# Eight weight rows to a partition: a new layout of the contraction index in a gather, FFN and residual kernel

## The chip, the cores and the metric

The kernel runs on one core of one Trainium2 chip. The metric is device time in microseconds (us) of one execution; the median of three runs of the kernel before is 582.98 us (581.53 to 585.49).

## The reference

`x` is 128 x 64 x 1024 in fp32 (batch, channel, position). Each batch picks one of 16 tables of 64 x 64 by its index and mixes its channels with it; the result goes through a 1024 x 1024 layer whose weights are int8, scaled by column in fp16; bias and `x` are added.

```python
def cond(x, condition, weights):          # weights: 16 x 64 x 64
    W = weights[condition]
    return jnp.einsum('bct,bcd->bdt', x, W)

def ffn(x, w_q, scale, bias):             # w_q: int8, 1024 x 1024
    w = w_q.astype(jnp.float16) * scale[None, :]
    return jnp.einsum('bsi,io->bso', x, w) + bias

out = x + ffn(cond(x, itok, cond_weights), w_q, scale, bias)
```

## The kernel before, in words

The kernel takes the two products in the other order: first g = x @ w over the 1024 positions, then the 64 x 64 mix of channels. Two batches make a pair of 128 rows, so there are 64 pairs. TensorE needs the contraction index, the position, on the partitions, so x has to be transposed: for each pair SyncE loads x in four quarters of 32 rows into `xq`, each with a group of 256 positions on each of the four blocks of 32 partitions (1 KB runs), and VectorE's block transpose (L352) turns the 32 x 32 blocks into `xt`, eight tiles `k` of 128 positions x 128 rows. Which position stands on which partition of which tile is free, as long as the weights are laid out alike: here partition 32 g + t of tile k holds position 256 g + 32 k + t. The weights come as eight transfers of 128 KB, tile k each, with 1 KB to a partition (L193).

To keep fp32 accuracy ScalarE takes a rounded high part `xt_hi` of `xt` (L280) and GpSimd the rest, `xt_lo` (L240). TensorE multiplies both with `w`: 2 x 8 matmuls of 128x512 into each half of `g_ps` (L431). ScalarE and VectorE split `g_ps` into high and low parts again, in `gg` (L293, L358), and four matmuls with the picked table (`cw`) give `o_ps` (L458). ScalarE copies one half of the rows to `low` (L341), VectorE adds (L422, `both`), and GpSimd adds `x` plus bias (L271, L262), which SyncE stores (L228). `x` is loaded once more for that, as `res` (L190, 4 KB rows).

All DMAs are issued by SyncE, in program order: the scale, `WQ_FIRST` weight transfers, the four quarters of pair 0, the other weight transfers, the quarters of pair 1, the indices, the table (two), the bias, the first `res`, the quarters of pairs 2 and 3; then, period by period, the quarters of four pairs ahead, the next `res`, and the store of two pairs back.

In the head, ScalarE widens the weight tiles to fp16 in order of k, each when its transfer has landed (L301); VectorE scales them (L367; GpSimd does tile 1, L246) and widens them to `w` (L374; ScalarE does tiles 3 and 5, L310). Into VectorE's order are put the two half transposes of pair 0, after tiles 0 and 1 (L380), and the whole transpose of pair 1, after tile 5 (`SECOND_TURN`). TensorE goes through pair 0 by tiles as they come: both halves for k = 0 to 3, then k = 4 to 7 of the first half, then of the second (`first_stage2`).

In the steady state each engine has one period to a pair. VectorE's order is: low part of the pair before, second half; transpose of two pairs ahead; low part of this pair, first half; the sums of the pair before. TensorE's is: first half of `g_ps`, the four `o_ps` matmuls of the pair before, second half.

Of the kernel before, what the change touches and what calls it, by code (L numbers as in the profile page):

```python
# [5 lines left out]
def cond_ffn_residual(  # L6
# [35 lines left out]
    Q = 32  # L42
    NQ = P // Q
    B, C, T = x.shape
    _, S, D = cond_w.shape
    O = bias.shape[0]
    BP = P // C
    PAIRS = B // BP
    KT = T // P
# [6 lines left out]
    GP = HALVES * BP  # L56
    DMA = 16
    WARM = 16
    WQ_FIRST = 3
    POOL_SCALES = [1]  # L60
    DVE_SCALES = [k for k in range(KT) if k not in POOL_SCALES]
    FIRST_HIGH = [2, 3]
# [6 lines left out]
    KH = KT // 2  # L69

    x_pairs = x.rearrange("(n b) c t -> n (b c) t", b=BP)
    out_pairs = out.rearrange("(n b) d o -> n (b d) o", b=BP)
    wq_tiles = w_q_words.rearrange("(g k t) o -> k g t o", g=NQ, t=Q)

    def rows(b):
        return slice(b * C, (b + 1) * C)

    def cols(h):
        return slice(h * NH, (h + 1) * NH)

    def exists(pair):

        return 0 <= pair < PAIRS if isinstance(pair, int) else True

    def at_least(eng, semaphore, value):

        if not isinstance(value, int) or value > 0:
            eng.wait_ge(semaphore, value)

    ctx = ExitStack()  # L90
    with ctx:  # L91
        def sb(name, shape, dt):
            return ctx.enter_context(nc.sbuf_tensor(name, shape, dt))
# [4 lines left out]
        def sem(name):  # L98
            return ctx.enter_context(nc.semaphore(name))
# [5 lines left out]
        wq_words = sb("wq_words", [P, KT, O // 4], int32)  # L105
# [8 lines left out]
        xq = [sb(f"xq{s}", [P, NQ, TQ], fp32) for s in range(SLOTS)]  # L114
# [13 lines left out]
        s_table = sem("table_loaded")  # L128
        s_scale = sem("scale_loaded")
        s_bias = sem("bias_loaded")  # L130
        s_wq = [sem(f"wq_loaded{k}") for k in range(KT)]
        s_wq16 = sem("wq16_ready")
        s_w16 = sem("w16_by_dve_ready")
        s_w16_pool = sem("w16_by_pool_ready")
# [8 lines left out]
        s_xt = sem("xt_ready")  # L143
# [19 lines left out]
        def rounds(eng, period, extra):  # L163


            def one(r):
                for s in range(SLOTS):
                    period(r * SLOTS + s, s, r)

            one(0)  # L170
            with eng.Fori(1, ROUNDS - 1) as r:
                one(r)
            one(ROUNDS - 1)
            for s in range(extra):
                period(PAIRS + s, s, ROUNDS)

        @block.sync
        def _(sp):
            def pair_of(ap, pair):
                return ap[pair, :, :] if isinstance(pair, int) else (  # L180
                    ap[bass.ds(pair, 1), :, :].rearrange("a p t -> (a p) t"))

            def load_quarters(pair, s):
                for q in range(NQ):
                    sp.dma_start(xq[s][:, q, :],  # L185
                                 pair_of(x_pairs, pair)[q * Q:(q + 1) * Q, :].rearrange("c (g t) -> g c t", g=NQ)
                                 ).then_inc(s_xq[s], DMA)

            def load_x(pair, s):
                sp.dma_start(res[s][:, :], pair_of(x_pairs, pair)).then_inc(s_x[s], DMA)  # L190

            def load_wq(k):
                sp.dma_start(wq_words[:, k, :], wq_tiles[k, :, :, :]).then_inc(s_wq[k], DMA)  # L193

            sp.dma_start(scale_bc[:, :], scale.rearrange("(a o) -> a o", a=1).to_broadcast([P, O])
                         ).then_inc(s_scale, DMA)
            for k in range(WQ_FIRST):
                load_wq(k)
            load_quarters(0, 0)
            for k in range(WQ_FIRST, KT):  # L200
                load_wq(k)
            load_quarters(1, 1)
            sp.dma_start(cond_sb[:, :], cond.rearrange("(a b) -> a b", a=1)).then_inc(s_cond, DMA)
            for b in range(BP):
                sp.dma_start(table[rows(b), :, :], cond_w).then_inc(s_table, DMA)
            sp.dma_start(bias_bc[:, :], bias.rearrange("(a o) -> a o", a=1).to_broadcast([P, O])
                         ).then_inc(s_bias, DMA)
            load_x(0, 0)
            for s in range(2, SLOTS):
                load_quarters(s, s)  # L210

            def period(pair, s, r):
                if exists(pair + SLOTS):
                    sp.wait_ge(s_xt, pair + 1)
                    load_quarters(pair + SLOTS, s)
                if exists(pair + 1):
                    t = (s + 1) % SLOTS
                    at_least(sp, s_out[t], DMA * (r + (s + 1) // SLOTS))
                    load_x(pair + 1, t)
                if isinstance(pair, int) and pair - 2 == LAST:  # L220
                    sp.wait_ge(s_res, PAIRS)
                    sp.dma_start(out_pairs[LAST, :, cols(0)], res[LAST % SLOTS][:, cols(0)]).then_inc(s_last_out, DMA)
                    sp.wait_ge(s_last_res, BP)
                    sp.dma_start(out_pairs[LAST, :, cols(1)], res[LAST % SLOTS][:, cols(1)]).then_inc(s_last_out, DMA)
                elif exists(pair - 2):
                    t = (s - 2) % SLOTS
                    sp.wait_ge(s_res, pair - 1)
                    sp.dma_start(pair_of(out_pairs, pair - 2), res[t][:, :]).then_inc(s_out[t], DMA)  # L228

            rounds(sp, period, 2)  # L230
            for s in range(SLOTS):
                sp.wait_ge(s_out[s], DMA * (ROUNDS - (s == LAST % SLOTS)))
            sp.wait_ge(s_last_out, DMA * HALVES)
# [43 lines left out]
        def _(act):  # L277
# [19 lines left out]
            nc.scalar.activation(table_load[:, :], idle[:, 0:1], ACT.Copy)  # L297

            for k in range(KT):
                act.wait_ge(s_wq[k], DMA)  # L300
                nc.scalar.activation(wq16[:, k, :], wq_sb[:, k, :], ACT.Copy).then_inc(s_wq16, 1)  # L301
                if k in FIRST_HIGH:
                    h = FIRST_HIGH.index(k)
                    ks = slice(h * KH, (h + 1) * KH)
                    act.wait_ge(s_xt if h else s_first["xt"], 1)
                    nc.scalar.activation(xt_hi[0][:, ks, :], xt[0][:, ks, :], ACT.Copy  # L306
                                         ).then_inc(s_xthi if h else s_first["xt_hi"], 1)
                if k - ACT_LAG in ACT_WIDENS:
                    act.wait_ge(s_w16, DVE_SCALES.index(k - ACT_LAG) + 1)
                    nc.scalar.activation(w[:, k - ACT_LAG, :], w16[:, k - ACT_LAG, :], ACT.Copy).then_inc(s_w_act, 1)  # L310
# [36 lines left out]
        def _(dve):  # L347
            nc.vector.memset(idle[:, :], 0.0).then_inc(s_idle, 1)  # L348

            def transpose(pair, s, r, two):  # L350
                dve.wait_ge(s_xq[s], DMA * NQ * (r + 1))
                nc.vector.transpose(xt[two][:, :, :].rearrange("p j (q c) -> p q j c", c=Q),  # L352
                                    xq[s][:, :, :].rearrange("p q (j t) -> p q j t", t=Q)).then_inc(s_xt, 1)

            def g_low(pair, two, h):
                for b in range(BP):
# [7 lines left out]
            for k in range(KT):  # L364
                if k in DVE_SCALES:
                    dve.wait_ge(s_wq16, k + 1)
                    nc.vector.tensor_tensor(w16[:, k, :], wq16[:, k, :], scale_bc[:, :], ALU.mult  # L367
                                            ).then_inc(s_w16, 1)
                if k in DVE_WIDENS:
                    if k in DVE_SCALES:  # L370
                        dve.wait_ge(s_w16, DVE_SCALES.index(k) + 1)
                    else:
                        dve.wait_ge(s_w16_pool, POOL_SCALES.index(k) + 1)
                    nc.vector.tensor_copy(w[:, k, :], w16[:, k, :]).then_inc(s_w_dve, 1)  # L374
                if k == SECOND_TURN:
                    transpose(1, 1, 0, 1)
                if k in FIRST_TURN:
                    h = FIRST_TURN.index(k)
                    dve.wait_ge(s_xq[0], DMA * NQ)
                    nc.vector.transpose(  # L380
                        xt[0][:, h * KH:(h + 1) * KH, :].rearrange("p j (q c) -> p q j c", c=Q),
                        xq[0][:, :, h * KH * Q:(h + 1) * KH * Q].rearrange("p q (j t) -> p q j t", t=Q)
                    ).then_inc(s_xt if h else s_first["xt"], 1)

            def period(pair, s, r):
# [6 lines left out]
                if exists(pair + 2) and not (isinstance(pair, int) and pair == 0):  # L392
                    dve.wait_ge(s_xtlo, pair + 1)
                    transpose(pair + 2, (s + 2) % SLOTS, r + (s + 2) // SLOTS, s % TWO)
                if exists(pair):
                    g_low(pair, s % TWO, 0)
                if isinstance(pair, int) and pair == 0:
                    dve.wait_ge(s_xtlo, 1)
                    transpose(2, 2, 0, 0)
# [123 lines left out]
```

## Time and profile before

| what | value |
|---|---|
| median of three runs | 582.98 us |
| span of the profiled execution | 579.6 us |
| TensorE matmul busy | 551.0 us (95%) |
| VectorE busy | 429.9 us (74%) |
| GpSimd busy | 444.0 us (77%) |
| ScalarE busy | 391.9 us (68%) |
| weight load of TensorE busy | 438.6 us (76%) |
| DMA queue's packets | 54.1% of 16 engines' span, 177 GB/s |

The span runs from the first to the last instruction of one profiled execution; the page gives no other time for it, so what lies around it is taken from the median. Busy shares are means over the whole span. The rows further down are read from the trace: a timeline row gives the start, the duration, engine, line, operation and, in brackets, how long the engine was idle before it and what ended that. A busy matmul counts its time in the pipeline, so matmuls that start 0.23 us apart can show 0.40 us each.

### The profile page before, as it was taken

To read this page: it belongs to the slowest core of one execution; us is meant where nothing else is said; L and a number is where in the kernel's file an instruction comes from. 1 tells how busy PE (TensorE), PEld (TensorE's weight loads), DVE (VectorE), ACT (ScalarE), POOL (GpSimd) and SP (SyncE) were. 2 spreads that over 40 slices of the span, in tenths; PEclk is the share of its full clock that TensorE was granted. 3 is DMA by queue.
4 is the path that set the end of the run, shared out by engine and by line. 5 is a ranking of instruction groups with operands and counts; after the bars stand their busy time and mean duration, and the time that the engine had idled before them with its cause. 6 is when DMAs were issued, how large, how long until landed. Compare 5 with 4: busy or idle time off the path is not lost.

```text
span 579.6 us, 9490 instructions
## 1 busy us (share of the span) xinstructions
PE 551.0 (95%) x2320; PEld 438.6 (76%) x2320; DVE 429.9 (74%) x468; ACT 391.9 (68%) x592; POOL 444.0 (77%) x198
## 2 busy tenths in 40 slices
PE   4569999999999999999999999999999999999994
PEld 1347788888888888888888888888888888888883
DVE  1587777777777777777787777778777877777766
ACT  3546677767676776777676767767776767677664
POOL 1145977888788878878888887888787788778774
PEclk8669999999999999999999999999999999999997
DMA  2524655555565556556655665566556655665522
GB/s 86 152 93 144 203 168 184 201 187 170 198 203 176 182 196 202 172 181 203 201 167 187 205 202 163 191 204 203 166 188 203 203 169 186 203 201 169 196 86 109
DMA packets 53882, 102.86 MB, mean 177 GB/s; under 512 B 3185, under 2 KB 36978, under 8 KB 53874
## 3 DMA queue, kind: packets, MB, share of 16 engines
q1 hardware_dynamic: 53874, 102.77, 54.1%
q8 instruction: 3, 0.05, 0.0%
q14 instruction: 5, 0.04, 0.0%
HBM read 69.21 MB, written 33.55 MB: 177 GB/s over the span
## 4 chain that ended last, share of the span: by engine, by line
PE 91%; SPq 3%; DVE 2%; DMA 2%; issue 1%; ACT 0%; DVEq 0%; ACTq 0%
PE g_ps L431 81%; PE o_ps L458 10%; DMA xq<-in_x_dram 2%; SPq L185 2%; SPq L193 1%; DVE w L374 1%; DVE both L422 0%; DVE res L411 0%; DVE xt L352 0%; DVE gg L358 0%; DVE w L367 0%; DVE both L405 0%; ACT low L341 0%; ACT gg L293 0%; DVEq L91 0%
## 5 line engine op out<-in xcount | busy, mean ns | idle before, releaser
L431 PE MATMUL g_ps<-w,xt_hi 128*128 128x512 f32 x1024 | 408.5, 399 | 19.9 <-POOL xt_lo L252 10.4
L431 PE MATMUL g_ps<-w,xt_lo 128*128 128x512 f32 x1024 | 408.6, 399 | 0.0
L293 ACT ACTIVATE gg<-g_ps 64x512 fp32r<-64x512 f32 x256 | 152.0, 594 | 153.5 <-PE g_ps L431 150.4
L431 PEld LDWEIGHTS g_ps<-w,xt_hi 128*128 128x128 f32 x1024 | 194.1, 190 | 68.7 <-issue 12.7
L431 PEld LDWEIGHTS g_ps<-w,xt_lo 128*128 128x128 f32 x1024 | 194.8, 190 | 47.0
L358 DVE TENSOR_TENSOR gg<-g_ps,gg 64x512 fp32r<-64x512 f32 x256 | 176.4, 689 | 70.0 <-ACT gg L293 63.6
L422 DVE TENSOR_TENSOR both<-o_ps,low 64x1024 f32<-64x1024 f32 x126 | 154.0, 1222 | 53.2 <-ACT low L341 51.3
L262 POOL TENSOR_TENSOR res<-res,both 128x1024 f32<-128x1024 f32 x64 | 153.5, 2398 | 44.0 <-DVE both L422 43.1
L271 POOL TENSOR_TENSOR res<-res,bias_bc 128x1024 f32<-128x1024 f32 x64 | 138.3, 2162 | 55.0 <-DMA res<-in_x_dram 54.9
L240 POOL TENSOR_TENSOR xt_lo<-xt,xt_hi 128x1024 fp32r<-128x1024 f32 x63 | 152.3, 2418 | 18.0 <-ACT xt_hi L280 18.0
L341 ACT ACTIVATE low<-o_ps 64x1024 f32<-64x1024 f32 x126 | 127.6, 1013 | 1.6
L352 DVE STREAM_TRANSPOSE xt<-xq 128x1024 f32<-128x1024 f32 x63 | 78.5, 1246 | 9.4 <-DMA xq<-in_x_dram 7.5
L280 ACT ACTIVATE xt_hi<-xt 128x1024 fp32r<-128x1024 f32 x63 | 66.9, 1062 | 6.8 <-DVE xt L352 5.3
L458 PE MATMUL o_ps<-gg,cw 128*128 128x512 f32 x256 | 70.0, 393 | 1.4 <-issue 1.0
L458 PEld LDWEIGHTS o_ps<-gg,cw 128*128 128x128 f32 x256 | 48.0, 188 | 13.8 <-issue 2.4
L286 ACT ACTIVATE cw<-parts 128x128 fp32r x128 | 35.5, 307 | 6.0 <-issue 3.5
L301 ACT ACTIVATE wq<-wq_words 128x1024 f16<-128x1024 int8 x8 | 8.3, 1049 | 5.2 <-DMA wq_words<-in_L_ffn_w_q_dram 5.2
L367 DVE TENSOR_TENSOR w<-wq,scale_bc 128x1024 f16<-128x1024 f16 x7 | 5.4, 787 | 7.6 <-ACT wq L301 7.6
L246 POOL TENSOR_TENSOR w<-wq,scale_bc 128x1024 f16<-128x1024 f16 x1 | 2.1, 2117 | 9.0 <-ACT wq L301 9.0
L463 PE MATMUL g_ps<-idle 128*128 128x512 f16 x16 | 6.5, 592 | 1.2 <-DVE idle L348 1.2
L374 DVE CAST w<-w 128x1024 fp32r<-128x1024 f16 x6 | 7.1, 1187 | 0.2
L252 POOL TENSOR_TENSOR xt_lo<-xt,xt_hi 128x512 fp32r<-128x512 f32 x2 | 2.7, 1332 | 5.4 <-ACT xt_hi L306 5.4
(18 smaller groups left out, 19.6 us busy)
## 6 DMA issues: line engine op xcount, KB each, us to landing
xq<-in_x_dram SPq DMA_DIRECT2D x256, 128.0 KB
res<-in_x_dram SPq DMA_DIRECT2D x64, 512.0 KB, 6.9
out_dram<-res SPq DMA_DIRECT2D x63, 512.0 KB, 7.6
wq_words<-in_L_ffn_w_q_dram SPq DMA_DIRECT2D x8, 128.0 KB
table<-in_L_cond_weights_dram SPq DMA_DIRECT2D x2, 256.0 KB, 6.3
out_dram<-res SPq DMA_DIRECT2D x2, 256.0 KB, 2.0
scale_bc<-in_L_ffn_scale_dram SPq DMA_DIRECT2D x1, 256.0 KB, 3.3
bias_bc<-in_L_ffn_bias_dram SPq DMA_DIRECT2D x1, 256.0 KB, 8.1
```

The lines of the kernel that those rows point to most:

```text
L240: nc.gpsimd.tensor_tensor(xt_lo[two][:, :, :], xt[two][:, :, :], xt_hi[two][:, :, :].bitcast(fp32), ALU.subtract).then_inc(s_xtlo, 1)
L262: nc.gpsimd.tensor_tensor(res[t][:, c], res[t][:, c], both[s % TWO][:, c], ALU.add).then_inc(s_res, 1)
L271: nc.gpsimd.tensor_tensor(res[s][:, :], res[s][:, :], bias_bc[:, :], ALU.add).then_inc(s_xb, 1)
L280: nc.scalar.activation(xt_hi[two][:, :, :], xt[two][:, :, :], ACT.Copy).then_inc(s_xthi, 1)
L286: nc.scalar.activation(cw[two][b][:, :], parts[:, bass.ds(c, 1), b * D:(b + 2) * D].bitcast(fp32) .rearrange("p a d -> p (a d)"), ACT.Copy ...
L293: nc.scalar.activation(gg[two][b][rows(b), cols(h)], g_ps[h][rows(b), :], ACT.Copy).then_inc(s_ghi, 1)
L341: nc.scalar.activation(low[rows(b), :], o_ps[b][rows(1 - b), :], ACT.Copy).then_inc(s_low, 1)
L352: nc.vector.transpose(xt[two][:, :, :].rearrange("p j (q c) -> p q j c", c=Q), xq[s][:, :, :].rearrange("p q (j t) -> p q j t", t=Q)).then ...
L358: nc.vector.tensor_tensor(gg[two][b][rows(1 - b), cols(h)], g_ps[h][rows(b), :], gg[two][b][rows(b), cols(h)].bitcast(fp32), ALU.subtract) ...
L422: nc.vector.tensor_tensor(both[(s - 1) % TWO][rows(b), :], o_ps[b][rows(b), :], low[rows(b), :], ALU.add).then_inc(s_both, 1)
L431: last = nc.tensor.matmul(g_ps[h][:, :], part[two][:, k, :], w[:, k, cols(h)], start=(k == 0 and part is xt_hi), stop=(k == KT - 1 and par ...
L458: return nc.tensor.matmul(o_ps[b][:, cols(h)], cw[two][b][:, :], gg[two][b][:, cols(h)], start=True, stop=True)
```

## The change

Position 8 p + k now stands on partition p of tile k. So a partition's share of the weights is eight whole rows, 8 KB in one piece of HBM, and the weights come in four transfers of 256 KB with two tiles each, 2 KB to a partition. x is loaded as before; its block transposes now take, for tile k, every eighth element of a row, that is 4 bytes at a step of 32. Two transfers (four tiles) instead of three (three tiles) are issued ahead of pair 0's x. There is one semaphore for two tiles. All shapes of `xt`, `w` and what follows are the same.

```diff
-    WQ_FIRST = 3
+    WQ_FIRST = 4
...
-    wq_tiles = w_q_words.rearrange("(g k t) o -> k g t o", g=NQ, t=Q)
+    WQ_STEP = 2
+    wq_rows = w_q_words.rearrange("(p k) o -> p k o", k=KT)
...
-        s_wq = [sem(f"wq_loaded{k}") for k in range(KT)]
+        s_wq = [sem(f"wq_loaded{k}") for k in range(0, KT, WQ_STEP)]
...
             def load_wq(k):
-                sp.dma_start(wq_words[:, k, :], wq_tiles[k, :, :, :]).then_inc(s_wq[k], DMA)
+                ks = slice(k, k + WQ_STEP)
+                sp.dma_start(wq_words[:, ks, :], wq_rows[:, ks, :]).then_inc(s_wq[k // WQ_STEP], DMA)
...
-            for k in range(WQ_FIRST):
+            for k in range(0, WQ_FIRST, WQ_STEP):
                 load_wq(k)
             load_quarters(0, 0)
-            for k in range(WQ_FIRST, KT):
+            for k in range(WQ_FIRST, KT, WQ_STEP):
                 load_wq(k)
...
-                act.wait_ge(s_wq[k], DMA)
+                act.wait_ge(s_wq[k // WQ_STEP], DMA)
...
                 nc.vector.transpose(xt[two][:, :, :].rearrange("p j (q c) -> p q j c", c=Q),
-                                    xq[s][:, :, :].rearrange("p q (j t) -> p q j t", t=Q)).then_inc(s_xt, 1)
+                                    xq[s][:, :, :].rearrange("p q (t j) -> p q j t", t=Q)).then_inc(s_xt, 1)
...
-                        xq[0][:, :, h * KH * Q:(h + 1) * KH * Q].rearrange("p q (j t) -> p q j t", t=Q)
+                        xq[0][:, :, :].rearrange("p q (t j) -> p q j t", t=Q)[:, :, h * KH:(h + 1) * KH, :]
```

## Rows read from the trace of the kernel before

**Rows 1.** Chain of waits, first 70 us: start us, us, what

```profile
19.25 10.32 DMA xq<-in_x_dram
...
35.56 8.99 PE g_ps L431 x26
```

**Rows 2.** Stretches: length, busy us (instructions) by engine, granted clock, DMA share, GB/s

```profile
core 0: us, PE busy (x) PEld busy (x) DVE busy (x) ACT busy (x) POOL busy (x), PEclk, DMA share, GB/s
22.00:30.00 8.00, 3.64 (x12) 2.59 (x10) 1.16 (x3) 3.60 (x4) 0.00 (x0) 0.87 0.76 193
30.00:36.00 6.00, 1.66 (x3) 0.94 (x4) 5.93 (x6) 2.95 (x3) 3.93 (x2) 0.57 0.27 96
36.00:44.00 8.00, 8.00 (x25) 5.87 (x25) 6.58 (x6) 4.06 (x7) 2.52 (x2) 0.68 0.27 94
100.00:550.00 450.00, 450.00 (x1933) 362.83 (x1932) 346.00 (x377) 316.61 (x482) 371.85 (x162) 1.00 0.58 189
```

**Rows 3.** Timeline of TensorE, 24 to 42 us

```profile
32.19 0.79 PE L431 MATMUL g_ps<-w,xt_hi 128*128 128x512 f32 x1 [6.55 <-DVE w L374]
...
35.56 0.80 PE L431 MATMUL g_ps<-w,xt_hi 128*128 128x512 f32 x1 [2.15 <-DVE w L374]
...
41.13 0.39 PE L431 MATMUL g_ps<-w,xt_hi 128*128 128x512 f32 x1
```

**Rows 4.** Timeline of VectorE and GpSimd, 14 to 42 us

```profile
15.17 0.71 DVE L380 STREAM_TRANSPOSE xt<-xq 128x512 f32<-128x512 f32 x1 [5.72 <-DMA xq<-in_x_dram]
...
22.80 0.69 DVE L367 TENSOR_TENSOR w<-wq,scale_bc 128x1024 f16<-128x1024 f16 x1 [0.74 <-ACT wq L301]
29.59 1.25 DVE L352 STREAM_TRANSPOSE xt<-xq 128x1024 f32<-128x1024 f32 x1 [6.10 <-DMA xq<-in_x_dram]
...
32.07 2.89 POOL L240 TENSOR_TENSOR xt_lo<-xt,xt_hi 128x1024 fp32r<-128x1024 f32 x1 [12.50 <-ACT xt_hi L280]
...
32.77 2.73 DVE L374 CAST w<-w 128x1024 fp32r<-128x1024 f16 x1
...
34.91 2.59 POOL L271 TENSOR_TENSOR res<-res,bias_bc 128x1024 f32<-128x1024 f32 x1
...
35.43 3.15 DVE L390 TENSOR_TENSOR parts<-table,parts 128x1024 fp32r<-128x1024 f32 x1
```

**Rows 5.** Timeline of SyncE's queue, first 25 us: start, us, issues

```profile
1.20 1.90 SPq L193 DMA_DIRECT2D wq_words<-in_L_ffn_w_q_dram  x3
...
8.34 6.93 SPq L193 DMA_DIRECT2D wq_words<-in_L_ffn_w_q_dram  x5
15.30 5.13 SPq L185 DMA_DIRECT2D xq<-in_x_dram  x4
...
22.22 1.15 SPq L205 DMA_DIRECT2D table<-in_L_cond_weights_dram  x2
```

**Rows 6.** Timeline of ScalarE, 5 to 17 us

```profile
6.86 1.06 ACT L301 ACTIVATE wq<-wq_words 128x1024 f16<-128x1024 int8 x1 [4.62 <-DMA wq_words<-in_L_ffn_w_q_dram]
...
9.56 1.06 ACT L301 ACTIVATE wq<-wq_words 128x1024 f16<-128x1024 int8 x1 [0.27 <-DMA wq_words<-in_L_ffn_w_q_dram]
...
15.91 0.63 ACT L306 ACTIVATE xt_hi<-xt 128x512 fp32r<-128x512 f32 x1 [5.30 <-DVE xt L380]
```

**Rows 7.** DMA rates of the first 10 us, in 40 slices of 0.25 us

```profile
GB/s 0 0 0 0 0 0 0 74 197 229 172 98 188 98 33 33 33 57 74 74 78 86 78 98 98 98 94 98 94 98 90 98 98 98 94 98 98 90 94 98
```

**Rows 8.** DMA rates, 300 to 316.76 us, in 40 slices of 0.42 us

```profile
GB/s 88 100 95 98 95 95 242 183 218 274 274 359 401 418 306 103 115 98 93 105 98 93 98 98 95 93 244 181 240 205 293 369 396 403 340 132 100 93 112 100
```

**Rows 9.** Groups of VectorE's instructions: count, busy us, mean ns, idle before

```profile
L352 DVE STREAM_TRANSPOSE xt<-xq 128x1024 f32<-128x1024 f32 x63 | 78.5, 1246 | 9.4 <-DMA xq<-in_x_dram 7.5
...
L380 DVE STREAM_TRANSPOSE xt<-xq 128x512 f32<-128x512 f32 x2 | 1.4, 706 | 5.7 <-DMA xq<-in_x_dram 5.7
```

**Rows 10.** Timeline of VectorE in a steady pair, 303 to 311 us

```profile
304.00 1.25 DVE L352 STREAM_TRANSPOSE xt<-xq 128x1024 f32<-128x1024 f32 x1
...
306.30 1.41 DVE L358 TENSOR_TENSOR gg<-g_ps,gg 64x512 fp32r<-64x512 f32 x2 [1.04 <-ACT gg L293]
...
308.44 2.48 DVE L422 TENSOR_TENSOR both<-o_ps,low 64x1024 f32<-64x1024 f32 x2 [0.74 <-ACT low L341]
```

## What was predicted

> **What bounds the kernel now.** I read the chain of waits first, cut to the first 70 us: the longest piece in it that is not TensorE is the load of `xq` for pair 1, 10.32 us of waiting, and from 35.56 us on the chain is nearly all matmuls [rows 1]. So there are two stages with different limits. The table by stretches says the same [rows 2]: from 100 to 550 us TensorE is busy 450.00 of 450 us at full clock, with 1933 matmuls; a pair has 36 (32 for `g_ps`, 4 for `o_ps`), so a pair takes 450 / 1933 x 36 = 8.38 us, and nothing but TensorE can shorten that. From 22 to 36 us it is busy only 5.30 of 14 us, and the granted clock is 0.87, then 0.57.
>
> Why does it stand still there? TensorE waits 6.55 us for VectorE until 32.19 and again until 35.56 [rows 3]. VectorE at that time is in program order: it finished the scale of weight tile 5 at 23.49, then came `transpose(1, ...)`, which waited 6.10 us for x of pair 1 and began at 29.59; tiles 6 and 7 are queued behind it, and their widenings give TensorE k = 6 and k = 7 [rows 4]. So the head of the kernel is set by when pair 1's x lands.
>
> And that is set by the one queue. SyncE issues three weight transfers, four quarters of pair 0, five weight transfers, four quarters of pair 1, and then the table [rows 5]; later issues take about 1.3 us each (5.13 us for four). The first and the third weight transfer let ScalarE start at 6.86 and 9.56 us, so they land (9.56 - 6.86) / 2 = 1.35 us apart, for 128 KB each [rows 6].
>
> **What a transfer of 2 KB runs costs.** All eight weight transfers have 128 runs of 1 KB, and 128 KB / 1.35 us is 97 GB/s, the level at which the rates by quarter microsecond sit flat from 5.75 us on [rows 7]. Is that a limit on bytes or on runs? In a steady pair the same queue moves 0.5 MB of x in runs of 1 KB and 1 MB of `res` and output in runs of 4 KB. It sits near 95 GB/s in 11 of 20 slices (4.6 us, 0.44 MB, so these are x) and rises to 401 and 418 GB/s in the other nine [rows 8]. Bytes are not the limit. `scale_bc`, 128 runs of 2 KB (from one repeated source), is the first thing moved, and the first slices that carry data go up to 197 and 229 GB/s [rows 7], about twice the level of 1 KB runs. So the ends are 1.35 us for a 256 KB transfer (runs are the limit) and 2.7 us (bytes are); I take 1.35, since the only 2 KB row lies at that end.
>
> **The change part by part.**
>
> *Eight weight transfers become four.* Everything behind them in the queue moves up by 4 x 1.35 = 5.4 us: x of pair 1, and likewise the table, the bias, the first `res` and x of pairs 2 and 3, so that none of these becomes the next late one. x of pair 1 would land at 29.59 - 5.4 = 24.2 us. It lands later than the queue alone makes it: nine transfers after x of pair 0 (there by 15.17 [rows 4]) give 15.17 + 9 x 1.35 = 27.3, against 29.59. The table, issued at 22.22 [rows 5], and what follows it share the engines with it then. I take that lag over unchanged, since the table moves up by the same 5.4 us; without it x of pair 1 would land at 21.9.
>
> *Two transfers instead of three ahead of pair 0's x, and one semaphore for two tiles.* x of pair 0 lands 1.35 us earlier. The first widening may wait for its 256 KB up to 1.35 us longer. Both are costed at nothing: the first matmul comes earlier, but TensorE then stands idle for k = 6 anyway, and ScalarE stands idle for 5.30 us between the third widening (done at 10.62) and 15.91 us [rows 6]. If that cover were gone the price would be 1.35 us.
>
> *The block transposes read with a step of 32 bytes.* 63 whole ones at 1.246 us and two halves at 0.706 us [rows 9]. Their difference gives (1246 - 706) / 512 = 1.055 ns an element and 0.166 us fixed. No instruction of the trace reads every eighth element. The lower bound is 1.246 us: the step is free. The upper bound is the farthest row of an instruction of 128x1024 32-bit elements with broken runs, L390, which writes 64 of every 192 elements: 3.15 us [rows 4] (partly beside GpSimd's 2.59 us instruction, so it is a generous bound). Between these I take that each element costs two steps instead of one, 0.166 + 2 x 1.055 x 1.024 = 2.33 us, near the middle (2.2); for a half 0.166 + 2 x 0.540 = 1.25 us. That is an estimate from rows, not a row.
>
> The Trainium skill (Advanced Engine Details and Errata, section Memory Cachelines) says that SBUF is read in lines of 16 bytes and that at least two accesses to a line are needed to hide its latency, so that a new line at each access costs; every read here would be on a new line. It gives no price and no row here shows one; by it the sum is not that of a free step, and how far off it can't say. Against it, the Trainium skill (VectorE: DVE Perf Modes, section Mode 1x (REGULAR)) says that the basic mode takes odd strides at one result a cycle, which would make the sum that of the free step.
>
> *Where the longer transpose goes in the steady state.* In a pair, VectorE's transpose starts at 304.00 and ends at 305.25; the next instruction waits for ScalarE until 306.30, so 1.05 us are idle; after it (1.41 us) VectorE idles 0.74 us more, until 308.44 [rows 10]. At 2.33 us the transpose ends at 306.33: 0.03 us late, and the 0.74 us take that up. So 62 steady transposes cost nothing. The cover ends at 1.246 + 1.05 + 0.74 = 3.0 us; and VectorE's whole work of a pair is 346.0 / 450 x 8.38 = 6.44 us [rows 2], so with a transpose over 8.38 - (6.44 - 1.25) = 3.2 us it becomes the bound. Whoever waits for a transpose (ScalarE's high part, GpSimd's low part) takes it up one pair later.
>
> *Where it goes in the head.* The two halves make VectorE reach the transpose of pair 1 at 23.49 - 1.35 + 2 x 0.54 = 23.2 us, before x lands (24.2): nothing. That transpose stands on the path: +1.08 us. Behind it the chain is as before, 35.56 - 29.59 = 5.97 us to k = 7, of which 2.73 us is the last widening, beside GpSimd's low part (32.07 to 34.96) [rows 4], then the rest of pair 0.
>
> **Sum.** -5.4 + 1.08 = -4.3 us. The profiled execution has a span of 579.6 us; the median is 582.98, 3.4 us more lying around the span or between executions. The span becomes 575.3, the time **578.7 us**, 0.7% less. Its own range: 577.7 if pair 1's x lands before 23.2 (5.3 us gained), to 580.5 if half of the gain of the queue is lost.
>
> **The rivals.**
>
> 1. *The step is free.* Transposes stay at 1.25 us; the gain is 5.4 us with x landing at 24.2, and up to 29.59 - (23.49 - 1.35) = 7.4 us if it lands before VectorE is there: 577.6 to 575.6 us. For it: the transpose already writes in blocks of 32 elements to eight places of its tile and still takes 1.055 ns an element. Against it: each read would leave its neighbours unused, which no fast row of the trace does.
>
> 2. *VectorE becomes the bound (the other side).* If an element takes four steps, a transpose takes 0.166 + 4 x 1.080 = 4.49 us, the pair 5.19 + 4.49 = 9.68 us, 1.30 more than TensorE's 8.38; some 61 pairs give 79 us, and the head loses 2.2 us more: about 660 us. It decides from 3.2 us a transpose on. For it: nothing in the trace excludes it but L390's 3.15 us, which was slowed by other things too.
>
> 3. *The four transfers are not shorter.* At 2.7 us each the queue is as before and only the 1.08 us stay: 584.1 us. Against it: the peaks of 401 GB/s and the first slices of `scale_bc`.
>
> 4. *The clock stays up.* 0.87 was granted over 22 to 30 us, in which TensorE fell idle, 0.57 over 30 to 36 and 0.68 over 36 to 44 [rows 2]. From 35.56 to 41.13 twelve steps took 5.57 us [rows 3], against 12 x 0.233 = 2.8 us at full clock (8.38 / 36 = 0.233). With the gap shortened by 4.3 us the clock might not fall to its lower level (1.2 of 2.4 GHz) before the dense work: a further 2.8 us, 575.9. Against it: from 25.64 us to k = 7 TensorE still has 35.56 - 25.64 - 4.3 = 5.6 us with two matmuls in them.
>
> **How the numbers follow.** Forecast 0.48; free step 0.22; VectorE bound 0.11; transfers not shorter 0.07; clock 0.12. The predicted time is that of the forecast. The range 575.0 to 584.5 takes in all but rival 2 and a combination of rivals 1 and 4 (under 575, 0.05). A measurement of this kernel can tell about 1% from no change (three runs lie 0.7% apart): 577.15 and 588.8 are the bounds. Faster: rival 4, half of rival 1 and a little of the forecast, 0.12 + 0.11 + 0.05 = 0.28. Slower: rival 2 and 0.01, 0.12. Within: 0.60.
>
> **What would show it.** Right: L352 near 2.3 us, the idle time of VectorE before L358 near zero in the first half of a pair and the pair still 8.38 us; pair 1's transpose starting near 24.2; k = 7 near 31.3. Wrong: rates of 97 GB/s while the weights load (rival 3); L352 over 3.2 us with TensorE waiting for `gg` in every pair (rival 2); L352 at 1.25 (rival 1); a granted clock of 1.00 past 31 us (rival 4). The term I trust least is the step of the transpose.

## The result, and the profile after

The changed kernel takes 573.72 us (573.21 to 574.57), 0.985 of the kernel before (95% interval 0.983 to 0.987), 1.5% faster. The prediction said 578.7 us with a range of 575.0 to 584.5, so the time lies below the range and the gain is twice what was forecast. The profiled execution took 574.57 us with a span of 571.2 us, 3.4 us around the span.

The steady state is untouched. The table by stretches of the changed kernel (same columns as [rows 2]) has 1933 matmuls in 450 us, as before; VectorE is busier by 54 us, and TensorE doesn't wait for it there:

```profile
core 0: us, PE busy (x) PEld busy (x) DVE busy (x) ACT busy (x) POOL busy (x), PEclk, DMA share, GB/s
0.00:7.00 7.00, 5.80 (x15) 2.14 (x16) 1.00 (x3) 3.42 (x6) 0.20 (x4) 1.00 0.48 151
7.00:15.00 8.00, 0.88 (x4) 0.42 (x2) 4.31 (x5) 3.53 (x6) 3.90 (x3) 0.69 0.49 155
...
22.00:30.00 8.00, 3.32 (x9) 2.34 (x9) 7.93 (x6) 4.31 (x6) 5.42 (x2) 0.82 0.27 95
...
100.00:550.00 450.00, 450.00 (x1933) 362.82 (x1932) 399.58 (x375) 317.70 (x482) 372.64 (x162) 1.00 0.57 188
```

The groups of VectorE's instructions show the price of the step: the whole transpose takes 2.28 us instead of 1.246 [rows 9], and the idle time ahead of L360 (L358 before) has shrunk from 70.0 to 13.4 us.

```profile
L360 DVE TENSOR_TENSOR gg<-g_ps,gg 64x512 fp32r<-64x512 f32 x256 | 176.4, 689 | 13.4 <-ACT gg L295 5.1
...
L354 DVE STREAM_TRANSPOSE xt<-xq 128x1024 f32<-128x1024 f32 x63 | 143.4, 2276 | 2.5 <-DMA xq<-in_x_dram 0.6
```

All of the gain is in the head. VectorE's timeline (lines two higher than in [rows 4]): x of pair 0 lands at 11.35 us instead of 15.17, the transpose of pair 1 starts at 20.61 instead of 29.59.

```profile
11.35 1.09 DVE L382 STREAM_TRANSPOSE xt<-xq 128x512 f32<-128x512 f32 x1 [3.69 <-DMA xq<-in_x_dram]
...
20.61 2.16 DVE L354 STREAM_TRANSPOSE xt<-xq 128x1024 f32<-128x1024 f32 x1 [0.56 <-DMA xq<-in_x_dram]
...
24.71 2.72 DVE L376 CAST w<-w 128x1024 fp32r<-128x1024 f16 x1
27.35 3.16 DVE L392 TENSOR_TENSOR parts<-table,parts 128x1024 fp32r<-128x1024 f32 x1
30.54 1.41 DVE L360 TENSOR_TENSOR gg<-g_ps,gg 64x512 fp32r<-64x512 f32 x2
```

TensorE's waits that count, against [rows 3]: k = 7 at 27.48 (35.56 before), the first half of pair 1 at 32.10 (40.16 before), that of pair 3 at 49.74 (58.38 before).

```profile
27.48 0.80 PE L433 MATMUL g_ps<-w,xt_hi 128*128 128x512 f32 x1 [2.63 <-DVE w L376]
...
32.10 0.48 PE L433 MATMUL g_ps<-w,xt_hi 128*128 128x512 f32 x1 [0.66 <-DVE gg L360]
...
49.74 0.47 PE L433 MATMUL g_ps<-w,xt_hi 128*128 128x512 f32 x1 [0.63 <-issue]
```

The last of these has no releaser shown, and it is there before the change too. Here is the kernel before at the same place, on GpSimd and TensorE:

```profile
51.41 2.15 POOL L271 TENSOR_TENSOR res<-res,bias_bc 128x1024 f32<-128x1024 f32 x1 [6.04 <-DMA res<-in_x_dram]
53.52 2.41 POOL L262 TENSOR_TENSOR res<-res,both 128x1024 f32<-128x1024 f32 x1
55.89 2.39 POOL L240 TENSOR_TENSOR xt_lo<-xt,xt_hi 128x1024 fp32r<-128x1024 f32 x1
...
58.38 0.47 PE L431 MATMUL g_ps<-w,xt_hi 128*128 128x512 f32 x1 [0.79 <-issue]
```

and GpSimd in the changed kernel:

```profile
42.77 2.15 POOL L273 TENSOR_TENSOR res<-res,bias_bc 128x1024 f32<-128x1024 f32 x1 [4.82 <-DMA res<-in_x_dram]
44.87 2.41 POOL L264 TENSOR_TENSOR res<-res,both 128x1024 f32<-128x1024 f32 x1
47.24 2.40 POOL L242 TENSOR_TENSOR xt_lo<-xt,xt_hi 128x1024 fp32r<-128x1024 f32 x1
```

In both, GpSimd waits for the second load of x for pair 1 (`res`), does its two sums in order and then the low part of pair 3, and TensorE starts pair 3 some 0.1 us after that ends (58.28 and 58.38 before, 49.64 and 49.74 after). So the last thing in the head is again a transfer of the same queue. From pair 3 on nothing stops TensorE: 58.38 - 49.74 = 8.64 us, and the spans differ by 579.6 - 571.2 = 8.4.

### The profile page after: what moved, and what is told of

It reads as the page before. It is cut to its first block, busy times and chain, and to the rows that moved or that the text cites. A ratio compares the mean times of both kernels' runs of the same rounds, so it can differ in the third digit from the quotient of the medians.

```text
span 571.2 us, 9486 instructions
## 1 busy us (share of the span) xinstructions
PE 549.1 (96%) x2320; PEld 437.6 (77%) x2320; DVE 495.1 (87%) x468; ACT 392.5 (69%) x592; POOL 444.8 (78%) x198
## 4 chain that ended last, share of the span: by engine, by line
PE 92%; DVE 3%; DMA 2%; SPq 1%; issue 1%; ACT 0%; ACTq 0%; DVEq 0%
PE g_ps L433 82%; PE o_ps L460 10%; DMA xq<-in_x_dram 2%; SPq L186 1%; DVE w L376 1%; DVE gg L360 0%; DVE parts L392 0%; DVE both L424 0%; DVE xt L354 0%; SPq L195 0%; DVE res L413 0%; DVE w L369 0%; DVE both L407 0%; ACT low L343 0%; ACT gg L295 0%
## 5 line engine op out<-in xcount | busy, mean ns | idle before, releaser
L360 DVE TENSOR_TENSOR gg<-g_ps,gg 64x512 fp32r<-64x512 f32 x256 | 176.4, 689 | 13.4 <-ACT gg L295 5.1
L354 DVE STREAM_TRANSPOSE xt<-xq 128x1024 f32<-128x1024 f32 x63 | 143.4, 2276 | 2.5 <-DMA xq<-in_x_dram 0.6
L465 PEld LDWEIGHTS g_ps<-idle 128*128 128x128 f16 x16 | 2.1, 139 | 4.8 <-issue 3.5
```

Source lines behind the costliest of these rows:

```text
L360: nc.vector.tensor_tensor(gg[two][b][rows(1 - b), cols(h)], g_ps[h][rows(b), :], gg[two][b][rows(b), cols(h)].bitcast(fp32), ALU.subtract) ...
```

## The experiments

Two theories of the gain. **A (groups):** the old weight transfers and x's quarters have the four groups of partitions as their outermost dimension and run on about four of the 16 DMA engines; a transfer with the 128 partitions outermost runs on all of them. The rows for it were there before the change: 0.27 of 16 engines is 4.3 engines, at 96 GB/s [rows 2]. **B (runs):** as the prediction had it, a run costs the same at 1 or 2 KB, only cheaper than I took it.

### The weights alone: length of run against number of groups

First, runs of 1 KB, with the partitions outermost.

```diff
-    WQ_STEP = 2
+    WQ_STEP = 1
```

> The changed kernel with its weights in eight transfers of 128 KB again, but still with the 128 partitions as the outermost dimension: runs of 1 KB. Theory A (groups): the old transfers had the four groups of 32 partitions outermost and ran on about four of the 16 DMA engines (DMA share 0.27 at 96 GB/s); the new ones run on all 16, and the length of the run does not matter. Then this kernel is like the changed one: pair 1's transpose starts at 20 to 22 us, time 573 to 575 us. Theory B (runs, the prediction's): a run costs the same at 1 or 2 KB, so eight transfers of 128 runs cost twice what four do: pair 1's transpose starts some 3 us later than in the changed kernel, at 23.5 us or after, time 576.5 us or more.

Measured: 573.48 us, 0.987 of the kernel before (0.985 to 0.988), the changed kernel's time with twice the transfers. VectorE:

```profile
21.17 2.20 DVE L354 STREAM_TRANSPOSE xt<-xq 128x1024 f32<-128x1024 f32 x1 [0.45 <-DMA xq<-in_x_dram]
```

Then the other way round, runs of 2 KB over four groups:

```diff
-    wq_rows = w_q_words.rearrange("(p k) o -> p k o", k=KT)
+    wq_rows = w_q_words.rearrange("(g m t j) o -> m g t (j o)", g=NQ, t=Q, j=WQ_STEP)
...
-                sp.dma_start(wq_words[:, ks, :], wq_rows[:, ks, :]).then_inc(s_wq[k // WQ_STEP], DMA)
+                sp.dma_start(wq_words[:, ks, :], wq_rows[k // WQ_STEP, :, :, :]).then_inc(s_wq[k // WQ_STEP], DMA)
```

> The changed kernel with four weight transfers of 256 KB in runs of 2 KB, but with four groups of 32 partitions as the outermost dimension of the source (row 256 g + 64 m + 2 t + j to partition 32 g + t, tile 2 m + j), so that the weights do not stand where x's positions do. Theory A (groups): 256 KB at 96 GB/s takes 2.7 us, the queue is as in the kernel before; pair 1's transpose starts at 28 to 30 us, time 581 to 585 us. Theory B (runs): like the changed kernel, 20 to 22 us and 573 to 575 us.

Measured: 581.73 us, 1.0005 of the kernel before (0.9995 to 1.0014). The whole gain is gone. VectorE, and the stretch from 7 to 15 us:

```profile
29.69 2.01 DVE L354 STREAM_TRANSPOSE xt<-xq 128x1024 f32<-128x1024 f32 x1 [4.65 <-DMA xq<-in_x_dram]
```

```profile
7.00:15.00 8.00, 0.50 (x3) 0.01 (x1) 1.39 (x2) 3.06 (x3) 2.41 (x1) 0.69 0.27 98
```

Share 0.27 and 98 GB/s, as with runs of 1 KB [rows 2]: between 1 and 2 KB the length of the run plays no part. Eight groups (`g=2 * NQ, t=Q // 2`) in the same place:

> As the kernel with four groups and runs of 2 KB, but with eight groups of 16 partitions outermost (weights and x's positions again do not match). Theory A (the outermost dimension sets how many engines work): eight engines, 256 KB at some 195 GB/s in 1.35 us, half of what four groups take; pair 1's transpose starts between the two, at 23 to 26 us, time 575.5 to 579 us. If any number other than four gets all engines: as the changed kernel, 20 to 22.5 us, 573 to 575 us. If all grouped patterns are alike: 29.7 us and 581.7 us, as with four groups.

Measured: 575.67 us, 0.990 (0.988 to 0.992), between the two as A has it.

```profile
23.52 2.04 DVE L354 STREAM_TRANSPOSE xt<-xq 128x1024 f32<-128x1024 f32 x1 [1.45 <-DMA xq<-in_x_dram]
```

The three make a scale, and it can be worked out. On the four engines that x's quarters use (taken to be among those that the weights use), the weights take 8 x 1.35 = 10.8 us if they go there whole [rows 6], 5.4 us if they are spread over eight, 2.7 over sixteen. So pair 1's transpose should start 10.8 - 5.4 = 5.4 and 10.8 - 2.7 = 8.1 us earlier than at 29.59. This is an estimate from those rows:

| outermost dimension, run | starts at | earlier by | worked out |
|---|---|---|---|
| 4 groups, 1 KB (before) | 29.59 | | |
| 4 groups, 2 KB | 29.69 | -0.1 | 0 |
| 8 groups, 2 KB | 23.52 | 6.1 | 5.4 |
| 128 partitions, 2 KB (changed; second profile) | 20.61; 21.42 | 9.0; 8.2 | 8.1 |
| 128 partitions, 1 KB | 21.17 | 8.4 | 8.1 |

The trace doesn't name engines; that it is the number of engines rests on the share, on this scale, and on the next part. The Trainium skill (DMA: Bandwidth & Descriptors, section Why a DMA increments its semaphore by 16 and not by 1) states it as a rule: the engines of a transfer are the largest number up to 16 that divides the outermost dimensions of both its sides. All the runs here agree with it.

### x's quarters spread as well

If A is right, x's own quarters are still on four engines in the changed kernel (0.27 and 95 GB/s over 22 to 30 us, above).

```diff
-                for q in range(NQ):
-                    sp.dma_start(xq[s][:, q, :],
-                                 pair_of(x_pairs, pair)[q * Q:(q + 1) * Q, :].rearrange("c (g t) -> g c t", g=NQ)
+                for g in range(NQ):
+                    sp.dma_start(xq[s][g * Q:(g + 1) * Q, :, :],
+                                 pair_of(x_pairs, pair)[:, g * TQ:(g + 1) * TQ].rearrange("(q c) t -> c q t", q=NQ)
```

> The changed kernel with x loaded by the group of partitions instead of by the quarter of rows: still four transfers of 128 KB in runs of 1 KB for a pair, but each goes to 32 partitions, with these 32 as the outermost dimension instead of the four groups. Theory A (groups): x's transfers run on all 16 engines too and take some 0.4 us instead of 1.35: x of pair 0 lands near 7.5 us instead of 11.35, x of pair 1 near 13, and VectorE reaches the transpose of pair 1 without waiting, near 16 us; the head is 4 us shorter, time 569 to 571 us; DMA rates above 200 GB/s from the start. Theory B (runs): nothing changes, 573 to 575 us, rates near 96 GB/s while x loads.

Measured: 568.98 us, 0.979 (0.977 to 0.981); measured again, 569.07 us, 0.979 (0.978 to 0.981).

> The changed kernel with x loaded by the group of 32 partitions, once more, beside the next two: 568.5 to 570 us.

VectorE's transpose of pair 1 no longer waits, pair 1 starts at 29.07 instead of 32.10, and the stall ahead of pair 3 is gone. VectorE, TensorE and the stretch from 7 to 15 us:

```profile
17.52 2.22 DVE L354 STREAM_TRANSPOSE xt<-xq 128x1024 f32<-128x1024 f32 x1
```

```profile
29.07 0.47 PE L433 MATMUL g_ps<-w,xt_hi 128*128 128x512 f32 x1 [0.47 <-DVE gg L360]
```

```profile
7.00:15.00 8.00, 2.85 (x7) 2.32 (x8) 6.73 (x8) 4.31 (x7) 5.04 (x3) 0.76 1.08 244
```

The rate of 7 to 15 us is 244 GB/s instead of 155 in the changed kernel (a share over 1 says that packets overlap in this view). The same edit on the kernel before, alone:

> The kernel before, with nothing changed but the way x is loaded: by the group of 32 partitions (these outermost), not by the quarter of rows (four groups outermost). Weights in eight transfers over four groups, transposes contiguous. Theory A (groups): x of pair 0 follows the third weight transfer by some 0.5 us (near 10 us, not 15.2), x of pair 1 no longer waits in the line of the four engines; the transpose of pair 1 starts at 18 to 20 us without waiting for x, time 569 to 573 us. Theory B (runs): x's runs are 1 KB as before, so nothing changes: 581 to 582 us.

Measured: 575.53 us, 0.988 (0.986 to 0.990). Faster, as A says and B doesn't, but the number was missed by 2.5 us at least: pair 1's transpose waits until 25.99, not 18 to 20.

```profile
25.99 1.25 DVE L352 STREAM_TRANSPOSE xt<-xq 128x1024 f32<-128x1024 f32 x1 [5.09 <-DMA xq<-in_x_dram]
```

```profile
23.64 1.06 ACT L301 ACTIVATE wq<-wq_words 128x1024 f16<-128x1024 int8 x1 [0.28 <-DMA wq_words<-in_L_ffn_w_q_dram]
```

The last weight tile lands only near 23.6 us here. My expectation spread x and left the weights on their four engines. If x's share on those four stands behind the weights there, it lands late, and that fits these rows; as the trace doesn't name engines, it is argued and not shown.

### The old layout, spread

Is the new layout needed at all? The kernel before with x by group, and its weights by group too, in its own layout and with contiguous transposes:

```diff
+    wq_groups = w_q_words.rearrange("(g k t) o -> g t k o", g=NQ, t=Q)
...
-            def load_wq(k):
-                sp.dma_start(wq_words[:, k, :], wq_tiles[k, :, :, :]).then_inc(s_wq[k], DMA)
+            def load_wq(h):
+                ks = slice(h * KH, (h + 1) * KH)
+                for g in range(NQ):
+                    sp.dma_start(wq_words[g * Q:(g + 1) * Q, ks, :], wq_groups[g, :, ks, :]).then_inc(s_wq[h], DMA)
...
```

> The kernel before in its old layout (contiguous transposes, position 256 g + 32 k + t on partition 32 g + t of tile k), but with every head transfer sent to 32 partitions, these outermost: x by the group, and the weights by the group too, in two times four transfers of 128 KB (tiles 0 to 3, then 4 to 7) in runs of 1 KB. Theory (the outermost dimension sets the engines, and nothing else of the changed layout brings the gain): all of the gain of x by group without the price of the step, 566 to 568.5 us. If the changed layout (2 KB runs, eight rows in a piece) has a part in it: 569 us or more.

Measured: 568.71 us, 0.977 (0.975 to 0.979), between the two ranges of the expectation and not to be told from the 569.07 us of the new layout with x by group. It beats the kernel before and the changed kernel without the change's layout, so the gain is the spreading, at least all but a small part. Nor does the place of the rows in HBM matter much: a weight transfer here reads 128 rows in one piece, one of the changed kernel reads two of every eight rows.

What is left open is a part of some 1.6 us. Without the step in the transposes, as here, the new layout with x by group takes 567.08 us, 0.974 (0.973 to 0.976; next section); the two intervals just overlap. The profiles have a reason for such a difference that is not the layout as such: the first weight tile waits for four transfers here, ScalarE starts it at 6.78 us (5.94 in that kernel), and pair 1 starts at 28.19 us (26.67 there):

```profile
6.78 2.95 ACT L301 ACTIVATE wq<-wq_words 128x1024 f16<-128x1024 int8 x3 [4.54 <-DMA wq_words<-in_L_ffn_w_q_dram]
```

```profile
28.19 0.66 PE L431 MATMUL g_ps<-w,xt_hi 128*128 128x512 f32 x1 [2.29 <-DVE gg L358]
```

### What the step costs

Contiguous transposes put back into the changed kernel (the two half transposes likewise), measured twice, the second time beside the changed kernel:

```diff
-                                    xq[s][:, :, :].rearrange("p q (t j) -> p q j t", t=Q)).then_inc(s_xt, 1)
+                                    xq[s][:, :, :].rearrange("p q (j t) -> p q j t", t=Q)).then_inc(s_xt, 1)
```

> The changed kernel with its block transposes reading contiguous elements as before (so x's positions do not stand where the weights do): the step of 32 bytes alone is taken away. If the step costs only the 0.9 us by which the transpose of pair 1 is longer in the head, and nothing in the steady state: L354 at 1.25 us, time 572 to 573.5 us, pair still 8.38 us. Rival: the longer transposes also cost in the steady state, through VectorE's later sums or GpSimd beside it: then this kernel is more than 2 us faster than the changed one, under 571.5 us.

> The changed kernel once more, beside the same runs of the kernel before as the next one, for a comparison below 1%: 573 to 574.5 us. The landing of x in the head differs between its profiles (11.35 us here, 13.04 us in the kernel without the step, which issues the same transfers), so a single profile is not enough for the price of the step.

> The changed kernel without the step in the transposes, once more (x's positions do not stand where the weights do). If the longer transpose is on the head's path by 0.9 us: 0.5 to 1.3 us faster than the changed kernel of this call. If something hides it: within 0.4 us. If it costs in the steady state too: more than 2 us faster.

Measured: 574.17 us the first time; the second time 574.14 us (0.987, 0.985 to 0.989) without the step and 574.24 us (0.987, 0.985 to 0.988) with it. No difference, so something hides the step. The chain on VectorE is shorter by 0.85 us (1.25 against 2.10 us for the transpose of pair 1), but TensorE starts pair 3 at the same time; with the step (first line) and without:

```profile
50.10 0.47 PE L433 MATMUL g_ps<-w,xt_hi 128*128 128x512 f32 x1 [0.24 <-issue]
```

```profile
50.30 0.47 PE L433 MATMUL g_ps<-w,xt_hi 128*128 128x512 f32 x1 [1.14 <-issue]
```

What the head gains is lost in a longer stall before pair 3. With x by group that stall isn't there, and the step should show:

> The same without the step in the transposes (x's positions do not stand where the weights do). In the changed kernel the step costs nothing that can be measured, by the theory because the start of pair 3 is set by the landing of pair 1's residual x (L273, at 42.8 us) and not by VectorE. With x by group nothing waits for that load, and VectorE's chain sets the head: two halves 0.38 us shorter each and one whole transpose 0.95 us shorter. So here the step should show: 1.0 to 2.0 us faster than the kernel above. If the step is hidden by something else in general: within 0.5 us. If it costs in the steady state: more than 3 us.

Measured: 567.08 us, 0.974 (0.973 to 0.976), against 569.07 us, 0.979 (0.978 to 0.981) with the step: 2.0 us, at the upper end of what was expected. Pair 1 starts at 26.67 (29.07 with the step):

```profile
26.67 0.47 PE L433 MATMUL g_ps<-w,xt_hi 128*128 128x512 f32 x1 [2.28 <-DVE gg L360]
```

The shape of the price, from one profile with four forms of transpose in the steady pairs:

```diff
+                    for j in range(step):          # step 2 or 4
+                        last = nc.vector.transpose(
+                            xt[two][:, :, :].rearrange("p (m j) (q c) -> p q m j c", c=Q, j=step)[:, :, :, j, :],
+                            xq[s][:, :, :].rearrange("p q (m t j) -> p q m j t", t=Q, j=step)[:, :, :, j, :])
...
```

> The changed kernel with four forms of the transpose in the steady pairs, by the slot: contiguous; a step of 8 elements; two halves with a step of 2 elements (8 bytes); four quarters with a step of 4 elements (16 bytes). The positions then match the weights in a quarter of the pairs only; time is not the point, the durations are. From 1.055 ns an element and 0.166 us fixed: without a price a half takes 0.71 us and a quarter 0.44; with a price of two steps an element 1.25 and 0.71. If what costs is that each read is on a new line of 16 bytes, the half with a step of 8 bytes is free (0.71) and the quarter with 16 bytes is not (0.6 to 0.7). If any step over one element costs: 1.1 to 1.25 and 0.6 to 0.7. If only a step over 16 bytes costs: 0.71 and 0.44.

```profile
L358 DVE STREAM_TRANSPOSE xt<-xq 128x1024 f32<-128x1024 f32 x16 | 36.1, 2258 | 0.5
L363 DVE STREAM_TRANSPOSE xt<-xq 128x256 f32<-128x256 f32 x64 | 35.5, 612 | 0.8 <-DMA xq<-in_x_dram 0.4
L363 DVE STREAM_TRANSPOSE xt<-xq 128x512 f32<-128x512 f32 x32 | 20.9, 691 | 0.5
L355 DVE STREAM_TRANSPOSE xt<-xq 128x1024 f32<-128x1024 f32 x15 | 18.7, 1246 | 0.5
```

A step of 8 bytes (L363, 512 elements) takes 0.691 us, no more than the contiguous half's 0.706 [rows 9]; a step of 16 bytes 0.612 us for 256 elements, where 0.44 would be free; a step of 32 bytes 2.26 us. The price begins between 8 and 16 bytes. That is what the rule on lines of 16 bytes says (the Trainium skill, Advanced Engine Details and Errata, section Memory Cachelines), and this run agrees with it.

### Is it the residual that holds pair 3?

```diff
             load_x(0, 0)
+            load_x(1, 1)
...
-                if exists(pair + 1):
+                if exists(pair + 1) and not (isinstance(pair, int) and pair == 0):
```

> The changed kernel with the load of pair 1's residual x put right behind pair 0's in the queue, ahead of the quarters of pairs 2 and 3. Theory: GpSimd's L273 of pair 1 (at 42.8 us behind that load), and through it the low part of pair 3, set the start of pair 3, where TensorE stood 0.24 to 0.63 us with no releaser shown. Then that idle time is gone and this kernel is 0.2 to 0.7 us faster than the changed one, 573.2 to 574 us. Rival: the stall of TensorE has another cause and stays.

> The same without the step in the transposes (positions and weights then do not match). Without the step the stall ahead of pair 3 was 1.14 and 1.35 us. Theory: with the residual early it is gone, and the 0.9 us that the step costs in the head show for the first time in this layout: 0.6 to 1.2 us faster than the kernel above, 572.3 to 573.3 us. Rival: no difference, within 0.3 us; then the step is hidden by something else.

Measured: 574.49 us (0.987, 0.985 to 0.989) with the step, 573.52 us (0.986, 0.983 to 0.988) without. The first expectation is half missed. The stall ahead of pair 3 is gone (in the chain of waits TensorE is unbroken from 42.51 us on), so the reading of that stall holds; but the time did not fall. One cost in its place shows: x of pair 3, now behind the load that was moved, comes late for VectorE, and pair 2 starts after a wait of 0.24 us. In the second profile of the changed kernel the stall ahead of pair 3 was no longer than that.

```profile
38.61 2.31 DVE L355 STREAM_TRANSPOSE xt<-xq 128x1024 f32<-128x1024 f32 x1 [1.44 <-DMA xq<-in_x_dram]
```

```profile
42.51 0.48 PE L434 MATMUL g_ps<-w,xt_hi 128*128 128x512 f32 x1 [0.24 <-DVE gg L361]
```

Without the step the same queue holds GpSimd at the next residual:

```profile
51.48 2.15 POOL L274 TENSOR_TENSOR res<-res,bias_bc 128x1024 f32<-128x1024 f32 x1 [3.49 <-DMA res<-in_x_dram]
```

One wait of the queue was exchanged for another. The two medians differ by 1.0 us, as expected, but their intervals overlap: whether the step shows in this order is not settled.

### A later turn for the transpose

With x by group VectorE doesn't wait for x of pair 1 any more, so its place after tile 5 need not hold (`SECOND_TURN = 7`, on the kernel with x by group).

> The changed kernel with x by group and the transpose of pair 1 put behind weight tile 7 instead of tile 5 in VectorE's order. With x by group VectorE no longer waits for x of pair 1, so tiles 6 and 7 can go first, and the last widening no longer runs beside GpSimd's low part (2.73 us there, 0.69 alone): k = 7 near 20.5 us instead of 24.45; pair 1 then waits for its low part, near 27 us instead of 29.07. Theory: 1.5 to 2.5 us faster than with the turn after tile 5, 566 to 568 us. Rival: the low part of pair 1 comes later than that and takes the place of the wait: within 0.7 us.

Measured: 571.04 us, 0.982 (0.980 to 0.983), 2.0 us slower than the 569.07 us with the turn after tile 5: neither the theory nor its rival. The first part came as expected, k = 7 at 20.86 us, but ScalarE's high part of pair 1 now delays the table's parts, and TensorE waits longer than before for `gg`:

```profile
20.86 0.50 PE L433 MATMUL g_ps<-w,xt_hi 128*128 128x512 f32 x1 [1.16 <-DVE w L376]
```

```profile
25.04 2.60 DVE L392 TENSOR_TENSOR parts<-table,parts 128x1024 fp32r<-128x1024 f32 x1 [2.07 <-ACT parts L325]
```

```profile
29.22 0.76 PE L433 MATMUL g_ps<-w,xt_hi 128*128 128x512 f32 x1 [5.76 <-DVE gg L360]
```

After those 5.76 idle us the granted clock was 0.75 over 30 to 36 us (1.00 with the turn after tile 5), and the first 16 matmuls of pair 1 took 5.69 us instead of 3.96.

## Why the prediction was wrong, step by step

- **What bounds the kernel.** Right: TensorE in the steady state, 8.38 us a pair before and after, and x of pair 1 in the head. Incomplete: a second path from the same queue, the residual of pair 1 through GpSimd to pair 3, ends later than the one I followed. In the first 70 us I read the chain of waits only to 35.56 us [rows 1]; it shows TensorE's 0.79 us without a releaser further on, at 57.58 us. It made no difference to the sum, because both move with the queue (9.0 and 8.6 us).
- **The price of a 256 KB transfer.** The step that failed. I asked "bytes or runs", and when the peaks of 401 and 418 GB/s ruled out bytes I took the number of runs as the limit, 1.35 us, and made it the lower end of the bounds too. There was a third answer, and its row stood in the text: 0.27 of 16 engines at 96 GB/s [rows 2]. A queue at a low rate while some 12 engines idle points to the number of engines, before bytes or runs. The 4 KB transfers of [rows 8] and `scale_bc` [rows 7] have 128 partitions outermost; I read their longer runs as the reason for their rates, and the kernel with runs of 1 KB and the partitions outermost was as fast as the one with 2 KB. On the four engines of x's quarters a transfer of 256 KB takes some 0.7 us by the scale above, half of my lower end. The term of the sum was -5.4 us; it measured -9.0 in the profile, -8.2 in a second one, and -8.1 is worked out above.
- **The range.** Too narrow for that reason: the true value of one term lay outside both of its ends. One sum in it is wrong too, to no effect: half of the queue's gain lost gives 582.98 - 2.7 + 1.08 = 581.4 us, not 580.5. With what was measured for the two terms of the sum, -9.0 and +0.9, it gives 582.98 - 8.1 = 574.9 us. Of the 1.2 us that are left, the median of three runs that the sum started from makes most: with a fourth run the kernel before is at 582.25 us, and beside the experiments at 581.4 to 581.8.
- **The step of the transpose.** Right in size, in part by luck, as two steps an element were chosen near the middle of wide bounds and not read from a row: 2.33 us forecast, 2.16 to 2.32 measured (mean 2.28); a half 1.25 forecast, 1.09 measured. Right that the steady state takes it up: the transpose ends at 306.27 and the next instruction starts at 306.30, where 1.05 us had been idle. The chain to k = 7 is longer by 6.87 - 5.97 = 0.90 us, 1.08 forecast. But as a term of the time it was 0.0 (574.24 against 574.14 us), because the end of the head is set by the queue and not by VectorE; only with x spread does it cost 2.0 us.
- **Landing of pair 0's x.** 13.8 us forecast (1.35 earlier), 11.35 measured, for the same reason.
- **The clock.** Rival 4 didn't happen: from 28.08 to 30.21 us the matmuls start 0.43 us apart again, at the lower level. It rose sooner than before, which made pair 0's rest some 0.6 us shorter, and a wait of 0.66 us for `gg` took that back: from k = 7 to pair 1 it is 32.10 - 27.48 = 4.62 us, against 40.16 - 35.56 = 4.60 before.

```profile
40.16 0.77 PE L431 MATMUL g_ps<-w,xt_hi 128*128 128x512 f32 x1
```

- **The rivals.** None of the four was the case. Rival 1 came nearest to the measured time (575.6 us), but by another mechanism: the step is not free.

## What to carry to other kernels

Read the share of busy DMA engines beside the rate: a low rate at a low share, while transfers wait in the queue, points to a transfer that uses few engines, and then the outermost dimension of its pattern is to be looked at before its runs. Here a rearrangement of the four transfers of x by partition group, and of the weights alike, gave 568.7 us without any new layout, 2.3% under the kernel before; the new layout alone gave 1.5%.

When two ends are set for an unknown price, ask for a third mechanism that satisfies the same rows. And where a stall of the bounding engine has no releaser shown, follow the other inputs of that instruction to their own waits: here the one behind it hid what the step costs in the changed kernel.

## What the runs showed of the hardware that was not expected

- A transfer with four groups outermost moves 96 to 98 GB/s at runs of 1 KB and of 2 KB alike. Over 7 to 15 us the mean rate is 155 GB/s with the weights alone spread (128 outermost) and 244 with x spread as well (32 outermost).
- A block transpose of 32-bit elements pays nothing for a step of 8 bytes (0.69 us for 512 elements) and about double for 32 bytes (2.26 against 1.25 us for 1024).
- The landing of the first x differs between executions with the same transfers ahead of it: 11.35 and 12.39 us in two profiles of the changed kernel, 13.04 and 12.64 in two of the one without the step. A single profile doesn't settle a microsecond in the head.
